# Cross-attention with an expert feed-forward, on one core: the first group's distance bins and the first tile's scores move ahead, and the later groups' distances and roots move into the tile loop

## The chip, the cores and the metric

The kernel runs on one core of a Trainium2 chip. The metric is the device time of one execution in microseconds. A core has TensorE (matrix products and transposes, into PSUM), VectorE, ScalarE, GpSimd and the SP engine, which here only issues transfers. The engines run side by side, each in its own program order, and wait for one another by semaphores.

## The reference, cut to what matters

```python
x = x + attention(layernorm(x), ctx, ctx, pos)       # x 32 x 64 x 128, 16 heads of 8
x = x + experts(layernorm(x))                        # 8 experts of 128 -> 512 -> 128, the best 2 of each token

def attention(query, key, value, positions, ...):
    scores = einsum('bhqd,bhkd->bhqk', Q, K) / SCALE
    diff = positions[:, :, None, :] - positions[:, None, :, :]
    dist = sqrt(sum(diff * diff, axis=-1))
    bins = clip((dist / MAX_DIST * DIST_BINS).astype(int32), 0, DIST_BINS)     # 5.0, 32
    attn = softmax(scores + dist_emb[bins].transpose(0, 3, 1, 2), axis=-1)
    ...
```

Every pair of positions of a sequence gets a bin of its distance, and each bin a bias per head, added to the scores.

## The kernel before

The 2048 tokens are 16 tiles of 128 (two sequences of 64 each) in 4 groups of 4 tiles; `g` is a group, `t` a tile. All engines are programmed by hand, in an order written out in the code; nothing is scheduled. A wait stands ahead of the instruction that needs it, and what comes behind it on that engine waits too. `link` adds a wait of an engine for its own last instruction.

*Projections.* Per group: transposes of the context (`ctx_transposes`, L1132) and of the normalised x (`x_transposes`, L1163), then `project_k` (L1139), `project_v` (L1152), `project_q` (L1172), each with an evacuation by ScalarE (`evac_ct`, `evac_k`, `values`, `evac_xt`, `evac_q`). VectorE makes the layer-norm statistics (L767, L770, L772), GpSimd the inverse deviation (`inverse_std`, L409), and VectorE the normalised rows (`normalise`, L780). SP spreads the keys of a group over a zeroed buffer KD with 8 transfers (`spread_keys`, L339).

*Bins.* Per group: differences of positions (L415 on GpSimd; group 0 on VectorE, L845), squares on ScalarE (`square`, L594), two sums and a clamp (`distances`, L421 to L423; group 0 on VectorE), the square root on ScalarE (`root`, L598), and five operations on VectorE (`negative_bins`, L787 to L791), of which L790 (`near`) and L791 (`binv`) are the last. `store_bins` (L295) writes them to DRAM, and for each tile `spread_bins` (L321) reads them back, broadcast over partitions, into BB. `one_hot` (L802) compares BB with the partition's bin.

*Tile loop.* TensorE adds the biases of tile t+2 from its one-hot (`biases`, L1219), its scores (`scores`, L1233, in two turns), transposes the probabilities of tile t (`p_transposes`, L1246) and forms their product with the values (`p_v`, L1258). VectorE takes the maximum (L884, mx) and subtracts it (L887, PR), makes the one-hot of tile t+2, divides by the sums and updates x (`after_attention`, L814 to L832; L826 writes AO). `add_bo` (L808) comes in tile 1. ScalarE takes the exponential (L661), copies the transposes (L668) and evacuates the transpose of the previous tile's AO (`aot`, L644, into AOT), which TensorE projects (L1272). Behind the tiles come the gate, the choice of experts and the experts.

The position and bin buffers share memory with the expert weights (in the rows `w_ei` and `w_eo` are differences, squared distances and roots as well); `early` is the transposed and the normalised rows.

## Time and profile before

| | |
|---|---|
| median of 3 runs | 214.26 us (214.04 to 214.47) |
| the profiled execution | 214.98 us |
| its span, first to last instruction | 213.0 us |
| TensorE busy in the span | 181.8 us (85%) |
| VectorE busy | 156.9 us (74%) |
| ScalarE busy | 109.9 us (52%) |
| GpSimd busy | 65.9 us (31%) |
| mean granted clock of TensorE | 0.946 |

Times in the rows further down are microseconds from the start of the span. A row of a timeline gives start, duration, engine, line, operation, output and inputs with their sizes and xcount, and in brackets how long the engine was idle ahead of it and who ended that. Consecutive instructions of one kind stand in one row. The span is 2.0 us shorter than the time of the same execution.

### The profile page before, as it was taken

How to read it: one execution, taken by the hardware profiler on the slowest of the kernel's cores; microseconds unless marked ns; L12 is line 12 of the kernel's file. 1: busy time of each engine (PE TensorE's matmuls, PEld its weight loads, DVE VectorE, ACT ScalarE, POOL GpSimd, SP SyncE). 2: the span in 40 equal slices, each digit the busy share in tenths (PEclk: the TensorE clock that was granted, in tenths of full speed). 3: DMA queues.
4: the chain of work that ended last, by engine and by line, in shares of the span. 5: the costliest groups of instructions: out<-in, count | busy, mean ns of one | idle time of the engine just before them, and what ended most of it. 6: DMA issues, size and time to landing. Idle time of an engine off the chain costs nothing.

```text
span 213.0 us, 6455 instructions
## 1 busy us (share of the span) xinstructions
PE 181.8 (85%) x2584; PEld 140.0 (66%) x2584; DVE 156.9 (74%) x413; ACT 109.9 (52%) x216; POOL 65.9 (31%) x120
## 2 busy tenths in 40 slices
PE   3768739888999999999999998999988775999981
PEld 2445317476877777777777665686772664899971
DVE  6499996899976797779677737987897741468465
ACT  3278854443344455445644579776701532977500
POOL 7353989000000200020002001528867674003400
PEclk9999996999699999999999999999999975599997
DMA  4993699318993848999300001100000022000007
GB/s 128 249 230 106 109 337 400 105 23 276 301 310 95 263 143 114 349 392 385 99 3 3 0 3 49 52 5 0 0 0 3 12 46 44 2 3 0 3 0 200
DMA packets 30438, 25.78 MB, mean 121 GB/s; under 512 B 8885, under 2 KB 24520, under 8 KB 30409
## 3 DMA queue, kind: packets, MB, share of 16 engines
q1 hardware_dynamic: 27032, 23.53, 37.7%
q10 hardware_dynamic: 3120, 1.31, 2.3%
q0 software_dynamic: 256, 0.52, 1.5%
q8 instruction: 21, 0.34, 0.6%
q14 instruction: 9, 0.07, 0.1%
HBM read 17.76 MB, written 2.36 MB: 94 GB/s over the span
## 4 chain that ended last, share of the span: by engine, by line
PE 51%; DVE 26%; ACT 7%; issue 6%; another core or an unknown queue 3%; POOL 2%; DMA 2%; SPq 1%; DVEq 1%; ACTq 0%
PE pair L1219 8%; PE pair L1233 6%; PE pair L1258 5%; PE pair L1246 5%; PE pair L1351 4%; PE pair L1303 4%; PE pair L1474 3%; DVE mx L884 3%; PE pair L1490 3%; PE pair L1503 3%; DVE PR L887 2%; DMA b_rows<-in_L_xattn_bv_dram 2%; ACT PR L661 2%; PE pair L1272 2%
## 5 line engine op out<-in xcount | busy, mean ns | idle before, releaser
L409 POOL TENSOR_TENSOR rstd<-vare,half_neg 128x4 f32<-128x4 f32 x8 | 9.9, 1241 | 99.0 <-DVE vare L836 90.3
L661 ACT ACTIVATE PR<-PR 128x1024 f32<-128x1024 f32 x16 | 16.9, 1056 | 24.9 <-DVE PR L887 24.9
L1219 PE MATMUL pair<-BD,OH 128*128 128x64 bf16 x768 | 26.6, 197 | 2.8 <-DVE OH L802 2.8
L1219 PEld LDWEIGHTS pair<-BD,OH 128*128 128x128 bf16 x768 | 26.1, 101 | 4.5 <-DVE BD L876 3.6
L668 ACT ACTIVATE PT<-pair 128x512 f32<-128x512 f32 x32 | 17.5, 595 | 18.5 <-PE pair L1246 18.4
L884 DVE TENSOR_REDUCE mx<-pair 128x16 f32<-128x1024 f32 x16 | 19.3, 1209 | 3.1 <-PE pair L1233 3.0
L1233 PE MATMUL pair<-KD,QT 64*64 64x256 f32 x256 | 21.4, 409 | 0.1
L1258 PEld LDWEIGHTS pair<-VD,PT 128*64 128x64 f32 x512 | 16.4, 138 | 6.9 <-issue 6.9
L1246 PE MATMUL pair<-ident,PR 128*128 128x128 f32 x128 | 17.8, 285 | 2.7 <-ACT PR L661 2.4
L887 DVE TENSOR_TENSOR PR<-pair,mx 128x1024 f32<-128x1024 f32 x16 | 19.6, 1224 | 0.5
L1246 PEld LDWEIGHTS pair<-ident,PR 128*128 128x128 f32 x128 | 14.9, 146 | 5.6 <-ACT PR L661 4.8
L1258 PE MATMUL pair<-VD,PT 128*64 128x18 f32 x512 | 18.1, 212 | 0.5 <-issue 0.5
L1351 PEld LDWEIGHTS pair<-w_go,SG 128*128 128x128 f32 x128 | 15.1, 192 | 3.3 <-issue 2.0
L1351 PE MATMUL pair<-w_go,SG 128*128 128x128 f32 x128 | 15.6, 276 | 0.9 <-DVE SG L948 0.7
L1303 PE MATMUL pair<-XN2T,w_gi 128*128 128x512 f32 x32 | 15.4, 596 | 0.3 <-ACT XN2T L657 0.3
L814 DVE TENSOR_TENSOR X<-X,pair 128x128 f32<-128x128 f32 x16 | 4.6, 287 | 14.4 <-PE pair L1272 14.3
L739 ACT ACTIVATE he<-pair,eb_exp 128x128 f32<-128x128 f32 x32 | 9.2, 369 | 10.0 <-remote 7.3
L687 ACT ACTIVATE GE<-pair,gb_exp 128x512 f32<-128x512 f32 x16 | 11.1, 694 | 5.5 <-PE pair L1303 5.4
L948 DVE SCALAR_TENSOR_TENSOR SG<-GE,GR 128x512 f32<-128x512 f32 x16 | 10.8, 687 | 4.0 <-ACT GR L688 3.8
L1474 PE MATMUL pair<-XG,w_ei 128*128 128x128 f32 x64 | 11.3, 335 | 2.6 <-DVE XG L1035 2.6
L802 DVE TENSOR_SCALAR OH<-BB,bin_id 128x2048 bf16<-128x2048 bf16 x16 | 12.0, 752 | 0.7 <-DMA BB<-bins_dram 0.7
L1474 PEld LDWEIGHTS pair<-XG,w_ei 128*128 128x128 f32 x64 | 10.3, 244 | 3.2 <-DVE XG L1035 2.9
(209 smaller groups left out, 364.6 us busy)
## 6 DMA issues: line engine op xcount, KB each, us to landing
BB<-bins_dram SPq DMA_DIRECT2D x16, 512.0 KB, 7.1
KD<-x2r SPq DMA_DIRECT2D x2, 2048.0 KB, 10.4
w_ei<-in_L_ffn_exp_wi_dram SPq DMA_DIRECT2D x8, 256.0 KB, 6.1
w_eo<-in_L_ffn_exp_wo_dram SPq DMA_DIRECT2D x8, 256.0 KB, 6.5
w_ei<-in_fside_BxSx_dram SPq DMA_DIRECT2D x8, 192.0 KB, 4.9
X<-in_x_dram SPq DMA_DIRECT2D x4, 256.0 KB, 6.9
KD<-KT SPq DMA_DIRECT2D x32, 32.0 KB, 2.7
x_dram<-XN SPq DMA_DIRECT2D x4, 256.0 KB, 2.8
```

The costliest lines, as they stand in the source:

```text
L661: nc.scalar.activation(PR[:, t % 2], PR[:, t % 2], ACT.Exp).then_inc(exp_done, 1)
L668: nc.scalar.activation(PT[:, t % 2, 4 * half:4 * half + 4, :].rearrange("p c n -> p (c n)"), PTP[half][:, :], ACT.Copy).then_inc(pt_ev, 1)
L802: nc.vector.tensor_scalar(OH[:, t % 2, :], BB[:, t % 4, :], bin_id[:, 0:1], None, ALU.is_equal).then_inc(oh_done, 1)
L884: link(nc.vector.reduce_max(mx[:, t % 2], rows, AX.XY))
L887: nc.vector.tensor_tensor(PR[:, t % 2].rearrange("p h (i k) -> p h i k", i=2), rows, mx[:, t % 2].unsqueeze(2).unsqueeze(3).broadcast_to([ ...
L1219: mm(o, OH[:, t % 2, i * P:(i + 1) * P], BD[:, s], start=(i8_ == 0 and s == 0), stop=False, skip_group_check=True)
L1233: last = mm(SPS[two + ih][b2 * L:(b2 + 1) * L, r * JH * L // 2:(r + 1) * JH * L // 2], QT[rows, g, q0:q0 + L], KD[rows, g % KBUF, :, q0 + ...
L1246: last = tr(PTP[half][:, c * P:(c + 1) * P], PR[:, t % 2, 2 * cc:2 * cc + 2, :].rearrange("p h k -> p (h k)"), ident[:, :])
L1258: last = mm(OPS[b2 * L:(b2 + 1) * L, c * VW:(c + 1) * VW], PT[:, t % 2, c, b2 * L:(b2 + 1) * L], VD[:, 2 * t + b2, c, :], start=True, stop ...
L1303: mm(SPS[n % 4][:, :], w_gi[:, c * P:(c + 1) * P], XN2T[:, GTOK * g:GTOK * (g + 1)], start=True, stop=True).then_inc(h_mm, 1)
L1351: last = mm(o[:, u * D:(u + 1) * D], SG[:, g % 2, c, u * P:(u + 1) * P], w_go[:, c, :], start=(c == 0), stop=(c == FC - 1))
L1474: last = mm(b[:, c * CAP:(c + 1) * CAP], w_ei[:, e, c * P:(c + 1) * P], XG[:, e * CAP:(e + 1) * CAP], start=True, stop=True)
```

## The change

SP loads the positions of group 0 first and the tables early, and stores group 0's bins between the third and the fourth key spread. The distance bins of group 0 come ahead of most projections on ScalarE and VectorE. On TensorE the scores of tile 0 come ahead of the projections of groups 1 to 3 that tile 0 does not need; the last x transposes and query projection move into the loop behind tile 2's scores. GpSimd waits for the second one-hot (oh_done at 2), then makes differences, squares and sums of groups 1 to 3. The square root becomes half the logarithm and an exponential. For groups 1 to 3 it stands in the tile loop, with three further bin operations, all on ScalarE; VectorE keeps two. The clamp of the squared distances goes; the logarithm has a bias of 1e-30 instead.

```diff
@@ -215,7 +216,7 @@
 LGB = [PTP[0], PTP[1], SPS[0], SPS[1]]
-KB, QB = [SPS[0], SPS[1], SPS[0], SPS[1]], [SPS[2], SPS[3], SPS[2], OPS]
+KB, QB = [SPS[0], SPS[1], SPS[3], SPS[2]], [SPS[2], OPS, MPS, MPS]
 CTP, XTP = (0, 1, 0, 0), (1, 1, 0, 1)
...
@@ -335,7 +337,7 @@
             sp.wait_ge(s_mm, TG * (g - KBUF + 1))
-        for j in range(JH):
+        for j in js:
             sp.dma_start(KD[j::JH, g % KBUF, j, :], KT[j::JH, g % KBUF, :]).then_inc(d_kd[g], 16)
...
@@ -343,26 +345,27 @@
+    load_pos(0)
     sp.dma_start(posT[:, :], pos.rearrange("b l c -> (b l c)").rearrange("(t n) -> t n", t=T)).then_inc(d_posq, 16)
-    load_pos(0)
+    load_x(0)
     for i, v in enumerate((bq, bk, bv)):
         sp.dma_start(brow[:, i, :], row(v)).then_inc(d_small, 16)
-    load_x(0)
-    load_x(1)
-    load_pos(1)
     load_cx(2)
-    load_x(2)
-    load_cx(3)
-    load_x(3)
-    spread_keys(0)
-    load_pos(2)
     sp.dma_start(tab[:, :], emb[0:NB, :].unsqueeze(1).broadcast_to([NB, JB, H])).then_inc(d_tab, 16)
     sp.dma_start(tab_last[:, :], emb[NB:NB + 1, :].broadcast_to([P, H])).then_inc(d_tab, 16)
+    load_x(1)
+    load_cx(3)
+    load_pos(1)
+    load_x(2)
+    load_x(3)
+    spread_keys(0, range(0, 3))
     store_bins(sp, 0)
-    load_pos(3)
+    spread_keys(0, range(3, JH))
     spread_bins(0)
+    load_pos(2)
     spread_bins(1)
     zero_keys(1)
+    load_pos(3)
     spread_bins(2)
...
@@ -412,15 +415,17 @@
         pool.wait_ge(d_pos[g], 32)
-        nc.gpsimd.tensor_tensor(df[:, ts], posq[:, ts, :].unsqueeze(2).broadcast_to([P, TG, L, 3]), posk[:, ts], ALU.subtract).then_inc(df_done[1], 1)
+        link(nc.gpsimd.tensor_tensor(df[:, ts], posq[:, ts, :].unsqueeze(2).broadcast_to([P, TG, L, 3]), posk[:, ts], ALU.subtract))
+    def squares(g):
+        link(nc.gpsimd.tensor_tensor(df[:, tiles(g)], df[:, tiles(g)], df[:, tiles(g)], ALU.mult))
...
         ts = tiles(g)
-        pool.wait_ge(sq_done, g + 1)
         link(nc.gpsimd.tensor_tensor(d2[:, ts], df[:, ts, :, 0], df[:, ts, :, 1], ALU.add))
-        link(nc.gpsimd.tensor_tensor(d2[:, ts], d2[:, ts], df[:, ts, :, 2], ALU.add))
-        nc.gpsimd.tensor_scalar(d2[:, ts], d2[:, ts], 1e-30, 1e30, ALU.max, ALU.min).then_inc(d2_done[1], 1)
+        nc.gpsimd.tensor_tensor(d2[:, ts], d2[:, ts], df[:, ts, :, 2], ALU.add).then_inc(d2_done[1], 1)
...
@@ -441,19 +448,21 @@
     inverse_std(0)
-    pool.wait_ge(posq_done, 1)
-    differences(1)
     pool.wait_ge(stats_ready, 2)
     inverse_std(1)
-    distances(1)
     pool.wait_ge(stats_ready, 3)
     inverse_std(2)
-    differences(2)
+    pool.wait_ge(posq_done, 1)
+    pool.wait_ge(oh_done, 2)
+    differences(1)
+    squares(1)
+    distances(1)
     pool.wait_ge(stats_ready, 4)
     inverse_std(3)
-    differences(3)
-    distances(2)
-    distances(3)
+    for g in range(2, NG):
+        differences(g)
+        squares(g)
+        distances(g)
     nc.gpsimd.memset(neg_alpha[:, :], -SELU_ALPHA)
...
@@ -553,7 +562,8 @@
     act.wait_ge(pool_const, WARM)
-    nc.scalar.activation(junk[:, :], lnalpha[:, :], ACT.Sqrt)
+    nc.scalar.activation(junk[:, :], lnalpha[:, :], ACT.Ln)
+    link, _n = chain(act, act_c)
...
@@ -590,49 +600,49 @@
     def square(g):
-        act.wait_ge(*by_maker(df_done, g))
+        act.wait_ge(df_done, g + 1)
         nc.scalar.activation(df[:, tiles(g)], df[:, tiles(g)], ACT.Square).then_inc(sq_done, 1)
...
     def root(g):
+        ts = tiles(g)
         act.wait_ge(*by_maker(d2_done, g))
-        nc.scalar.activation(dv[:, tiles(g)], d2[:, tiles(g)], ACT.Sqrt).then_inc(root_done, 1)
+        link(nc.scalar.activation(dv[:, ts], d2[:, ts], ACT.Ln, bias=shifts[:, 0:1]))
+        last = nc.scalar.activation(dv[:, ts], dv[:, ts], ACT.Exp, scale=0.5)
+        if g >= 1:
+            link(last)
+            link(nc.scalar.activation(dv[:, ts], dv[:, ts], ACT.Identity, scale=NB / MAX_DIST, bias=shifts[:, 1:2]))
+            link(nc.scalar.activation(rt[:, ts], dv[:, ts], ACT.Identity, bias=shifts[:, 2:3]))
+            last = nc.scalar.activation(sm[:, ts], rt[:, ts], ACT.Square, scale=MAX_DIST / NB)
+        last.then_inc(root_done, 1)
...
     evac_ct(0)
+    square(0)
     act.wait_ge(d_small, 48)
...
     evac_ct(1)
-    square(0)
+    act.wait_ge(pool_const, PART)
+    root(0)
     act.wait_ge(dve_const, BIASES)
...
     values(0)
-    root(0)
+    evac_k(1)
     evac_ct(2)
-    evac_k(1)
+    evac_xt(0)
     values(1)
-    square(1)
-    evac_xt(0)
+    evac_q(0)
     evac_k(2)
     evac_ct(3)
-    evac_q(0)
     values(2)
     evac_k(3)
-    root(1)
     evac_xt(1)
+    evac_q(1)
     values(3)
-    evac_q(1)
-    square(2)
-    evac_xt(2)
-    square(3)
-    evac_q(2)
-    root(2)
-    root(3)
-    nc.scalar.activation(junk[:, :], lnalpha[:, :], ACT.Exp)
-    evac_xt(3)
...
@@ -659,8 +669,9 @@
         nc.scalar.activation(PR[:, t % 2], PR[:, t % 2], ACT.Exp).then_inc(exp_done, 1)
-        if t == 0:
-            evac_q(3)
+        if t < 2:
+            evac_xt(2 + t)
+            evac_q(2 + t)
         if t >= 2:
...
@@ -669,7 +680,9 @@
             aot(t - 1)
-        if t == 0:
+        if 1 <= t < NG:
+            root(t)
+        if t == 1:
             store_bins(act, 1)
...
@@ -784,9 +797,10 @@
         dve.wait_ge(root_done, g + 1)
-        link(nc.vector.tensor_scalar(dv[:, ts], dv[:, ts], NB / MAX_DIST, 2.0 ** 23, ALU.mult, ALU.add))
-        link(nc.vector.tensor_scalar(rt[:, ts], dv[:, ts], -2.0 ** 23, None, ALU.add))
-        link(nc.vector.scalar_tensor_tensor(out=sm[:, ts], in0=rt[:, ts], scalar=(MAX_DIST / NB) ** 2, in1=rt[:, ts], op0=ALU.mult, op1=ALU.mult))
+        if g == 0:
+            link(nc.vector.tensor_scalar(dv[:, ts], dv[:, ts], NB / MAX_DIST, 2.0 ** 23, ALU.mult, ALU.add))
+            link(nc.vector.tensor_scalar(rt[:, ts], dv[:, ts], -2.0 ** 23, None, ALU.add))
+            link(nc.vector.scalar_tensor_tensor(out=sm[:, ts], in0=rt[:, ts], scalar=(MAX_DIST / NB) ** 2, in1=rt[:, ts], op0=ALU.mult, op1=ALU.mult))
         link(nc.vector.tensor_tensor(near[:, ts], sm[:, ts], d2[:, ts], ALU.is_gt))
...
@@ -842,30 +856,23 @@
     dve.wait_ge(d_pos[0], 32)
-    nc.vector.tensor_tensor(df[:, first], posq[:, first, :].unsqueeze(2).broadcast_to([P, TG, L, 3]), posk[:, first], ALU.subtract).then_inc(df_done[0], 1)
+    nc.vector.tensor_tensor(df[:, first], posq[:, first, :].unsqueeze(2).broadcast_to([P, TG, L, 3]), posk[:, first], ALU.subtract).then_inc(df_done, 1)
+    dve.wait_ge(pool_const, PART)
+    link(nc.vector.tensor_scalar(part_i[:, 1:2], part_i[:, 0:1], JB.bit_length() - 1, None, ALU.logical_shift_right))
+    link(nc.vector.tensor_copy(bin_f[:, :], part_i[:, 1:2]))
+    link(nc.vector.tensor_scalar(bin_id[:, :], bin_f[:, :], -1.0, None, ALU.mult))
+    link(nc.vector.reduce_sum(jmask[:, :], ident[:, :].rearrange("p (b j) -> p j b", j=JB), AX.X))
+    dve.wait_ge(sq_done, 1)
+    link(nc.vector.tensor_tensor(d2[:, first], df[:, first, :, 0], df[:, first, :, 1], ALU.add))
+    nc.vector.tensor_tensor(d2[:, first], d2[:, first], df[:, first, :, 2], ALU.add).then_inc(d2_done[0], 1)
     dve.wait_ge(bias_tr, 1)
...
     statistics(0)
-    dve.wait_ge(sq_done, 1)
-    link(nc.vector.tensor_tensor(d2[:, first], df[:, first, :, 0], df[:, first, :, 1], ALU.add))
-    link(nc.vector.tensor_tensor(d2[:, first], d2[:, first], df[:, first, :, 2], ALU.add))
-    nc.vector.tensor_scalar(d2[:, first], d2[:, first], 1e-30, 1e30, ALU.max, ALU.min).then_inc(d2_done[0], 1)
+    negative_bins(0)
     dve.wait_ge(d_wq, 16)
...
     normalise(0)
-    dve.wait_ge(pool_const, IDENT)
-    link(nc.vector.reduce_sum(jmask[:, :], ident[:, :].rearrange("p (b j) -> p j b", j=JB), AX.X))
-    negative_bins(0)
-    statistics(1)
-    statistics(2)
-    normalise(1)
-    statistics(3)
-    normalise(2)
-    dve.wait_ge(pool_const, PART)
-    link(nc.vector.tensor_scalar(part_i[:, 1:2], part_i[:, 0:1], JB.bit_length() - 1, None, ALU.logical_shift_right))
-    link(nc.vector.tensor_copy(bin_f[:, :], part_i[:, 1:2]))
-    link(nc.vector.tensor_scalar(bin_id[:, :], bin_f[:, :], -1.0, None, ALU.mult))
     dve.wait_ge(d_tab, 32)
...
@@ -874,9 +881,11 @@
         nc.vector.tensor_scalar(BD[:, :, :, j], tab_h[:, :, :], jmask[:, j:j + 1], None, ALU.mult).then_inc(dve_const, 1)
+    statistics(1)
     one_hot(0)
+    normalise(1)
     one_hot(1)
-    normalise(3)
+    statistics(2)
     for t in range(T):
...
@@ -886,12 +895,16 @@
                                 mx[:, t % 2].unsqueeze(2).unsqueeze(3).broadcast_to([P, H, 2, L // 2]), ALU.subtract).then_inc(sub_done, 1)
+        if t < 2:
+            normalise(2 + t)
+        if t == 0:
+            statistics(3)
         if t + 2 < T:
...
             after_attention(t - 2 if t >= 2 else None, t - 1)
-        if t + 1 < NG:
-            negative_bins(t + 1)
+        if 1 <= t < NG:
+            negative_bins(t)
         if t % TG == 1:
...
@@ -1157,18 +1170,20 @@
             pe.wait_ge(ct_ev, (2, 0, NG)[g])
+        elif g == 1:
+            pe.wait_ge(xt_ev, 1)
         else:
-            pe.wait_ge(xt_ev, g // 2 + 1)
+            pe.wait_ge(pt_ev, 2)
         for u in range(TG):
...
         pe.wait_ge(xt_ev, g + 1)
-        if g == 2:
-            pe.wait_ge(q_ev, 1)
+        if g in (1, 2):
+            pe.wait_ge(v_ev, 2 * (g + 2))
         if g == 3:
-            pe.wait_ge(v_ev, 2 * NG)
+            pe.wait_ge(q_ev, 3)
         mm(QB[g][:, :], w_q[:, :], XT[:, g % 2, :], start=True, stop=True).then_inc(q_mm, 1)
...
@@ -1179,28 +1194,23 @@
     project_k(0)
+    ctx_transposes(1)
     pe.wait_ge(perm_done, 2)
...
     last.then_inc(bias_tr, 1)
-    ctx_transposes(1)
     pe.wait_ge(d_wv, 16)
     project_v(0)
+    project_k(1)
     ctx_transposes(2)
-    project_k(1)
+    x_transposes(0)
     project_v(1)
-    project_k(2)
-    x_transposes(0)
-    ctx_transposes(3)
     pe.wait_ge(dve_const, WQ_SCALED)
     project_q(0)
+    project_k(2)
+    ctx_transposes(3)
     project_v(2)
     project_k(3)
-    x_transposes(1)
-    project_v(3)
-    project_q(1)
-    x_transposes(2)
-    project_q(2)
...
@@ -1273,12 +1285,15 @@
     scores(0, 0)
+    scores(0, 1)
+    x_transposes(1)
+    project_q(1)
+    project_v(3)
     biases(1)
-    scores(0, 1)
     scores(1, 0)
     scores(1, 1)
-    x_transposes(3)
-    project_q(3)
+    x_transposes(2)
+    project_q(2)
...
@@ -1321,6 +1336,9 @@
             out_project(t - 1)
+        if t == 0:
+            x_transposes(3)
+            project_q(3)
...
     def gate_correction():

```

**ScalarE, tiles 0 to 2 of the loop.** Before (`w_eo`, `w_ei` are the distances; PR the probabilities, PT their transposes):

```order
L661 ACTIVATE PR<-PR 128x1024 [waits sub_done]
L590 ACTIVATE QT<-pair,bcols 128x512 [waits q_mm]
L668 ACTIVATE PT<-pair 128x512 [waits p_tr] x2
L295 DMA bins_dram<-binv 64x4x64 [waits bins_done]
L295 DMA bins_dram<-binv 64x4x64
L661 ACTIVATE PR<-PR 128x1024 [waits sub_done]
L668 ACTIVATE PT<-pair 128x512 [waits p_tr] x2
L644 ACTIVATE AOT<-pair,bcols 128x128 [waits d_late,ao_tr]
L661 ACTIVATE PR<-PR 128x1024 [waits sub_done]
```

The same engine with the change, from the copies of tile 1's transposes to the exponential of tile 2:

```order
L679 ACTIVATE PT<-pair 128x512 [waits p_tr] x2
L654 ACTIVATE AOT<-pair,bcols 128x128 [waits d_late,ao_tr]
L610 ACT_TABLE_LOAD
L610 ACTIVATE w_eo<-w_ei,shifts 128x256 [waits d2_done_pool]
L611 ACT_TABLE_LOAD
L611 ACTIVATE w_eo<-w_eo 128x256 [waits act_c]
L614 ACTIVATE w_eo<-w_eo,shifts 128x256 [waits act_c]
L615 ACTIVATE w_eo<-w_eo,shifts 128x256 [waits act_c]
L616 ACTIVATE w_eo<-w_eo 128x256 [waits act_c]
L297 DMA bins_dram<-binv 64x4x64 [waits bins_done]
L297 DMA bins_dram<-binv 64x4x64
L671 ACTIVATE PR<-PR 128x1024 [waits sub_done]
```

Between the evacuation of AOT and the next exponential now stand two table loads and five linked activations, and in tile 1 the store of the bins, which stood in tile 0. Tiles 2 and 3 have the same piece without the store.

**VectorE, tile 1.** With the change (L893 is the maximum, L896 the subtraction, L793 the normalisation, L816 the one-hot of tile 3, L840 AO of tile 0, L804 and L805 near and binv of group 1, L822 add_bo):

```order
L893 TENSOR_REDUCE mx<-pair 128x16 [waits s_mm]
L896 TENSOR_TENSOR PR<-pair,mx 128x1024 [waits dve_c]
L793 TENSOR_SCALAR early<-X,mv,rstd 128x128 [waits xt_tr,rstd_done]
L793 TENSOR_SCALAR early<-X,mv,rstd 128x128 x3
L816 TENSOR_SCALAR OH<-BB,bin_id 128x2048 [waits s_mm,d_bb3]
L832 RECIPROCAL rsum<-pair 128x16 [waits pv_mm]
L840 TENSOR_TENSOR AO<-pair,rsum 128x128 [waits rsum_done]
L804 TENSOR_TENSOR w_eo<-w_eo,w_ei 128x256 [waits root_done]
L805 TENSOR_TENSOR binv<-w_eo 128x256 [waits dve_c]
L822 TENSOR_TENSOR X<-X,bo_b 128x512 [waits d_late]
L893 TENSOR_REDUCE mx<-pair 128x16 [waits s_mm,dve_c]
```

In the kernel before, the bins of group 1 stand in tile 0 and those of group 2 in tile 1, with five operations each. Now those of group 1 stand in tile 1, and the two that are left wait for root_done, with the maximum of tile 2 behind them.

## Rows read from the trace of the kernel before

**Rows 1.** The page: TensorE's granted clock in 40 slices of 5.3 us, in tenths.

```profile
PEclk9999996999699999999999999999999975599997
```

**Rows 2.** Timeline of TensorE, around the tiles 0 to 5.

```profile
32.34 2.21 PE L1219 MATMUL pair<-BD,OH 128*128 128x64 bf16 x48 [2.83 <-DVE OH L802]
...
40.54 1.12 PE L1172 MATMUL pair<-early,w_q 128*128 128x512 f32 x2 [0.69 <-ACT early L586]
...
47.08 1.09 PE L1246 MATMUL pair<-ident,PR 128*128 128x128 f32 x8 [0.58 <-ACT PR L661]
...
48.12 1.56 PE L1219 MATMUL pair<-BD,OH 128*128 128x64 bf16 x48
...
53.61 1.97 PE L1246 MATMUL pair<-ident,PR 128*128 128x128 f32 x8 [1.28 <-ACT PR L661]
...
66.24 1.04 PE L1246 MATMUL pair<-ident,PR 128*128 128x128 f32 x8
...
71.52 1.04 PE L1246 MATMUL pair<-ident,PR 128*128 128x128 f32 x8
```

**Rows 3.** Timeline of ScalarE and its DMA queue.

```profile
10.61 0.83 ACT L594 ACTIVATE w_eo<-w_eo 128x768 f32<-128x768 f32 x1
...
35.52 0.42 ACT L598 ACTIVATE w_eo<-w_ei 128x256 f32<-128x256 f32 x1 [2.63 <-POOL w_ei L423]
35.96 1.28 ACT L634 ACT_TABLE_LOAD   x1
37.25 0.20 ACT L634 ACTIVATE junk<-lnalpha 128x1 f32<-128x1 f32 x1
...
43.57 1.51 ACTq L295 DMA_DIRECT2D bins_dram<-binv  x2
45.97 1.06 ACT L661 ACTIVATE PR<-PR 128x1024 f32<-128x1024 f32 x1 [2.42 <-DVE PR L887]
...
48.74 0.37 ACT L644 ACTIVATE AOT<-pair,bcols 128x128 f32<-128x128 f32 x1
52.50 1.06 ACT L661 ACTIVATE PR<-PR 128x1024 f32<-128x1024 f32 x1 [3.38 <-DVE PR L887]
```

**Rows 4.** Timeline of VectorE.

```profile
8.02 0.96 DVE L845 TENSOR_TENSOR w_eo<-posq,w_ei 128x768 f32<-128x768 f32 x1 [2.23 <-DMA w_ei<-in_fside_BxSx_dram]
...
38.15 1.22 DVE L884 TENSOR_REDUCE mx<-pair 128x16 f32<-128x1024 f32 x1 [2.99 <-PE pair L1233]
...
47.00 0.28 DVE L787 TENSOR_SCALAR w_eo<-w_eo 128x256 f32<-128x256 f32 x1
...
48.26 0.53 DVE L790 TENSOR_TENSOR w_eo<-w_eo,w_ei 128x256 f32<-128x256 f32 x1
...
49.25 0.69 DVE L808 TENSOR_TENSOR X<-X,bo_b 128x512 f32<-128x512 f32 x1
49.98 1.22 DVE L884 TENSOR_REDUCE mx<-pair 128x16 f32<-128x1024 f32 x1
...
52.38 0.74 DVE L802 TENSOR_SCALAR OH<-BB,bin_id 128x2048 bf16<-128x2048 bf16 x1
...
53.56 0.27 DVE L826 TENSOR_TENSOR AO<-pair,rsum 128x128 f32<-128x128 f32 x1
```

**Rows 5.** Timeline of SP's DMA queue.

```profile
12.05 5.19 SPq L339 DMA_DIRECT2D KD<-KT  x8
...
19.95 2.31 SPq L295 DMA_DIRECT2D bins_dram<-binv  x2
```

**Rows 6.** Broadcasts into BB: the one issued at 46.5, and the page's median of 16.

```profile
L321 SPq DMA_DIRECT2D BB<-bins_dram x1: 569/569/569, 46.5 to 46.5; - x1
...
DMA to landing us min/median/max: 3.5/3.5/3.5
...
BB<-bins_dram SPq DMA_DIRECT2D x16, 512.0 KB, 7.1
```

**Rows 7.** Timeline of GpSimd: the differences of one group.

```profile
24.45 1.68 POOL L415 TENSOR_TENSOR w_eo<-posq,w_ei 128x768 f32<-128x768 f32 x1
```

## What the change was predicted to do

> **What bounds the kernel now.** I read the 40 slices first [rows 1]: TensorE's granted clock is below full in two of the early slices, and the rest of the start is made of waits. Then I followed TensorE through the attention tiles [rows 2]. The score work of tile 0 begins at 32.34, after 2.83 us idle that a one-hot of VectorE ended. From tile to tile I use the start of the eight probability transposes (L1246): 47.08 for tile 1, 53.61 for tile 2, 66.24 for tile 4 and 71.52 for tile 5. From tile 4 on TensorE has no gap worth the name: the next tile follows 5.28 us later, and it stays near that for the remaining tiles. So the start of tile 4's transposes, 66.24, is the reference: whatever the change does before it moves the end by the same amount, since behind it the program is the same and TensorE is full. The rows of 66.24 and 71.52 name no wait. Before it TensorE isn't full: 47.08 to 53.61 is 6.53 us, 1.25 more than 5.28, and the row of 53.61 shows 1.28 us of waiting for the exponential of ScalarE.
>
> Next the loop through the three other engines [rows 3, 4], which limits tiles 1 to 3. I write E(t) for the end of VectorE's subtraction (L887), where ScalarE starts the exponential of tile t. E(1) is 45.97 and E(2) 52.50. From E(t) ScalarE does the exponential, TensorE transposes, ScalarE copies and at 48.74 evacuates AOT(t-1), done at 49.11: 3.14 us after E(1). From the start of the reduction (49.98) to E(2) is 2.52 us. Before the reduction VectorE has the bins: near and binv (L790, L791) together take 48.26 to 49.25, 0.99 us, and add_bo takes 49.25 to 49.98, 0.73 us, once, in tile 1.
>
> **The change, part by part.**
>
> *Earlier bins and scores of tile 0.* SP stores the bins of group 0 at 19.95, behind eight key spreads that alone take 5.19 us [rows 5]. In the change the distance chain comes straight behind the differences (done at 8.02 + 0.96 = 9.0 [rows 4]; the loads ahead of them are ordered otherwise now, which I take as nothing): square 0.83, two adds of 256 elements like near's 0.53 each, Ln 0.42, a table load 1.28, Exp 0.42 [rows 3, 4], some 0.3 of hand-overs: 13.3. Then the five bin operations, 47.00 to 49.25 in a later group, 2.25 us: the bins end near 15.6. The store starts near 16, as only three key spreads stand ahead; with its two issues (2.31 us) and the other five spreads (5/8 of 5.19 = 3.2 us) BB(0) is issued near 21.5. A broadcast lands after 3.5 us at 46.5, after 7.1 in the median [rows 6], so BB(0) lands between 25 and 28.6, and I take 26. The constants, the table and the first statistics fit ahead of its landing. Tile 0's biases take 2.2 us (32.34 row) and its scores about as long, so they end near 31, and its reduction starts near 32, behind a second one-hot and a set of statistics, where it started at 38.15 [rows 4]: a lead of 6 us. The position load, the first of SP's queue now, can delay the transposes behind posT by up to 2 us; that is hidden, as TensorE waits for the one-hot.
>
> *What takes the lead back in tiles 0 and 1.* Between E(0) (near 34.5) and the reduction of tile 1 VectorE now has a normalisation of four instructions, one set of statistics and a one-hot whose BB(2) goes through the queue behind a 2 MB fill; before, it had the one-hot and the bins (0.74 and 2.25 us [rows 4]). Two of the new three are about as dear as what went; the fill in the queue decides, and I get the reduction at 39 and E(1) near 41.5, 4.4 ahead of 45.97. Then comes what only the change has: normalise(3) behind E(1) (to about 44, an estimate of 2 to 2.5 us for its four instructions), and ahead of tile 1's transposes on TensorE the last x transposes, their copy and the last projection: half of the 1.09 of eight transposes, then the 0.69 and 1.12 of row 40.54, 2.4 us [rows 2]. With the scores of tile 2 ahead of them until about 44.5, tile 1's transposes start near 47.0 (47.08 before) and AOT(0) ends near 49.2 (49.11 before). Bounds: 45 if nothing of this is in the way, 51 if BB(2) is 2 us later. I take 49.2: the lead is spent.
>
> *Roots in the tile loop.* root(g) for groups 1 to 3 now stands on ScalarE in tiles 1, 2, 3, behind AOT(t-1) and ahead of the exponential of t+1. As the order above shows, it issues two table loads and five activations, each waiting for the one before. A load took 1.28 us (35.96, and the next activation starts at 37.25, right at its end), a 128x256 activation 0.42 [rows 3], a hand-over between linked instructions 0.04 as on VectorE: 2 x 1.28 + 5 x 0.42 + 0.2 = 4.9 us. Bounds: 4.7 without hand-overs, 5.6 if a bias column and the wait add 0.15 to each. What it takes from VectorE (three bin operations of group g, 47.00 to 48.26) is 1.3 us per group. But VectorE's two remaining operations wait for it, and the reduction of t+1 stands behind them. So this is a chain without cover: AOT(t-1) end, root 4.9, near and binv 1.0, reduction and subtraction 2.5, then E(t+1), and 3.1 later the end of AOT(t), where it begins again. One round is 11.5 us against 5.3 to 6.6 before. Before, the root was one activation and done ahead; ScalarE's idle 3.38 us ahead of the exponential at 52.50 [rows 3] is too short for 4.9 + 1.0 + 2.5.
>
> The Trainium skill (ScalarE: Activation LUTs, What ACT_TABLE_LOAD costs) puts a switch at 1.28 us plus 1.38 of drain. The rows show the 1.28 and no drain. By the page the six loads would cost 8.3 us more, the time would be 243 instead of 235, an estimate from that page.
>
> *Bins of group 1 arrive late.* They are needed for one_hot(4), which stands on VectorE right behind E(2), with the sums of tile 1 behind it. Before: ScalarE issues the store at 43.57, BB(4) is issued at 46.5, 2.9 later, and lands after 3.5 us [rows 3, 6], at 50.0, ahead of the one-hot at 52.38 [rows 4]. Now the bins exist only after root(1): their end is 49.2 + 4.9 + 1.0 = 55.1, BB(4) lands at 55.1 + 2.9 + 3.5 = 61.5, while E(2) is 55.1 + 0.7 + 2.5 = 58.3. VectorE stands 3.2 us; AO(1) ends at 61.5 + 1.45 (52.38 to the end of L826 at 53.83) = 63.0, AOT(1) at 63.7 (a transpose, a copy), instead of 58.3 + 3.1 = 61.4.
>
> *GpSimd's distances.* They start once one_hot(1) is done, near 31, behind one rstd: differences 1.68 [rows 7], squares of the same 768 elements (not in the trace; I take the same, at most double), and two adds of a third of the elements each, at most 1.7 together: group 1 by 38, groups 2 and 3 by 44 and 49. They are wanted at 49.2, 63.7 and 76. They cost nothing, and even twice as long is covered.
>
> **The sum.** AOT(1) end 63.7; root 68.6; bins 69.6; E(3) = 72.1. AOT(2) end: 3.1 later, and 0.9 more since TensorE has stood idle and takes the transposes at 1.97 instead of 1.09 us, as at 53.61 after a wait [rows 2]: 76.1. Root 81.0, bins 82.0, E(4) = 84.5, tile 4's transposes 1.1 later (52.50 to 53.61): 85.6. Against 66.24 that is +19.4. At tile 4 TensorE again starts after a long idle: transposes +0.9 and biases +0.6 (2.21 against 1.56) on the now full engine, +1.5. Sum +20.9. The profiled execution took 214.98 (span 213.0 plus 2.0); its time would be 235.9. The median of the runs is 214.26, so 235.2.
>
> **The rivals.**
> *A, one table set* (0.10): Ln and Exp served by one set, the loads gone. The Trainium skill (ScalarE: Activation LUTs, Table sets) says ln then exp needs one load, as one set has both. The order shows a load ahead of each, and the rows show that each load of the order ran. Without the six loads the three rounds are 7.7 us shorter: 227.5.
>
> *B, dearer switches or a later start* (0.10): something more per switch (1.3 us each gives 8), or BB(2) to BB(4) late by 2 to 4 us, or TensorE at the lower clock through all of tiles 1 to 3. 240 to 244.
>
> *C, faster* (0.07): the lead of tile 0 survives. The place is the gap ahead of the exponential in tiles 1 to 3. It decides if root(t) ends before VectorE gets to near(t), that is if it is hidden behind the one-hot and the sums of tile t-1 (1.4 us): then the rounds are VectorE's, each 1.3 us shorter than before, and the lead of 4 to 6 us stays: 208 to 210. Against it: 4.9 us of root by rows that were measured twice.
>
> *D, no change* (0.03): the lead and the roots cancel, 214; it would take a root of 1 to 2 us.
>
> **How the numbers follow.** My own forecast has 0.70: 235, its own range 230 to 241 (E(1) and AOT(0) -4 to +2; root 4.7 to 5.6, three times, -0.6 to +2; the cold starts 0 to +4). The range 226 to 241 takes in A and leaves out C, D and most of B, near 0.2. A change under 0.2% can't be told from none here. Faster 0.07, same 0.02, slower 0.91.
>
> **What the profile of after would show.** Six table loads inside tiles 1 to 3; the reduction of tile 0 near 32; the exponentials of tiles 1, 2, 3, 4 near 41.5, 58, 72, 84.5; near(t) waiting for ScalarE 3 to 5 us in each; the one-hot of tile 4 waiting for BB about 3 us; TensorE idle some 5 us in each of tiles 2 to 4, a granted clock below 1 there, and 5.3 us a tile from tile 4 on. I am wrong if the loads aren't executed, if roots run ahead of the sums, or if tile 4's transposes start before 80.

## The result and the profile after

With the change the kernel takes 241.56 us (240.48 to 245.08, 10 runs); the kernel before took 214.95 us (214.04 to 217.21, 10 runs) beside it. The ratio is 1.1223 with a 95% interval of 1.1167 to 1.1279. The forecast was 235.0, with a range of 226 to 241: the direction and the main chain were right, one cost was missing, the loss was larger (+26.6 us instead of +20.9), and the time lies 0.6 us outside the range. Medians here are of all runs; a few runs of each version are 1.5% or more above its fastest, and the ratios and the table of pieces further down leave these out. The profiled execution took 242.55 us with a span of 240.4 us.

The page of the profile after. The first row is busy time by engine, the second TensorE's granted clock in 40 slices, now of 6.0 us:

```profile
PE 188.2 (78%) x2584; PEld 144.9 (60%) x2584; DVE 152.1 (63%) x403; ACT 122.3 (51%) x231; POOL 66.5 (28%) x123
...
PEclk9999979979557595899999999999999996779997
```

TensorE is busy for 188.2 us and no longer 181.8. From 60 to 102 us (the 11th to the 17th slice) the granted clock is at 0.5 to 0.8 in six of seven slices, where it was full before [rows 1]; its mean over these 42 us is 0.68, and TensorE is busy for 24.4 of them, against 1.00 and 40.8 before. I take this lower clock as a consequence of the gaps that the next views show: it is 0.93 from 52 to 60 us and 0.50 from 60 to 66, where TensorE is busy for 0.8 us, and with the early roots (an experiment below), where those gaps are gone, the page shows 9 in every slice from the 10th to the 32nd.

TensorE, the probability transposes (L1256 now) of tiles 0 to 5. These rows answer [rows 2]:

```profile
42.25 1.04 PE L1256 MATMUL pair<-ident,PR 128*128 128x128 f32 x8
...
52.15 1.53 PE L1256 MATMUL pair<-ident,PR 128*128 128x128 f32 x8
...
65.24 1.97 PE L1256 MATMUL pair<-ident,PR 128*128 128x128 f32 x8 [7.41 <-ACT PR L671]
...
80.06 1.97 PE L1256 MATMUL pair<-ident,PR 128*128 128x128 f32 x8 [4.53 <-ACT PR L671]
...
92.85 1.97 PE L1256 MATMUL pair<-ident,PR 128*128 128x128 f32 x8 [5.76 <-ACT PR L671]
...
100.07 1.04 PE L1256 MATMUL pair<-ident,PR 128*128 128x128 f32 x8
```

Tile 1 starts 5.1 us later than before, tile 2 11.6, tile 4 26.6 (92.85 against 66.24). Behind tile 4 almost nothing is added: the span is 27.4 us longer in all, so the rest of the program gives 0.8 us. Each long gap is put down to ScalarE's exponential. So the next view is ScalarE, from AOT(0) to the exponential of tile 2 (it answers [rows 3]):

```profile
54.22 0.37 ACT L654 ACTIVATE AOT<-pair,bcols 128x128 f32<-128x128 f32 x1
54.61 1.28 ACT L610 ACT_TABLE_LOAD   x1
55.90 0.51 ACT L610 ACTIVATE w_eo<-w_ei,shifts 128x256 f32<-128x256 f32 x1
56.43 1.28 ACT L611 ACT_TABLE_LOAD   x1
57.72 0.42 ACT L611 ACTIVATE w_eo<-w_eo 128x256 f32<-128x256 f32 x1
...
58.71 0.63 ACT L615 ACTIVATE w_eo<-w_eo,shifts 128x256 f32<-128x256 f32 x1
59.38 0.54 ACT L616 ACTIVATE w_eo<-w_eo 128x256 f32<-128x256 f32 x1
61.01 1.34 ACTq L297 DMA_DIRECT2D bins_dram<-binv  x2
64.13 1.06 ACT L671 ACTIVATE PR<-PR 128x1024 f32<-128x1024 f32 x1 [4.21 <-DVE PR L896]
```

The two loads and five activations stand between AOT(0) (54.22) and the exponential of tile 2 (64.13), 5.3 us without a gap. The exponential then waits 4.21 us for VectorE. VectorE itself (it answers [rows 4]):

```profile
27.53 0.75 DVE L816 TENSOR_SCALAR OH<-BB,bin_id 128x2048 bf16<-128x2048 bf16 x1 [5.38 <-DMA BB<-bins_dram]
28.20 1.11 DVE L793 TENSOR_SCALAR early<-X,mv,rstd 128x128 f32<-128x128 f32 x4
...
33.86 1.22 DVE L893 TENSOR_REDUCE mx<-pair 128x16 f32<-128x1024 f32 x1
...
36.25 3.64 DVE L793 TENSOR_SCALAR early<-X,mv,rstd 128x128 f32<-128x128 f32 x4
...
44.45 4.43 DVE L793 TENSOR_SCALAR early<-X,mv,rstd 128x128 f32<-128x128 f32 x4
...
49.74 0.29 DVE L840 TENSOR_TENSOR AO<-pair,rsum 128x128 f32<-128x128 f32 x1
59.95 0.50 DVE L804 TENSOR_TENSOR w_eo<-w_eo,w_ei 128x256 f32<-128x256 f32 x1 [9.91 <-ACT w_eo L616]
...
67.71 0.75 DVE L816 TENSOR_SCALAR OH<-BB,bin_id 128x2048 bf16<-128x2048 bf16 x1 [3.62 <-DMA BB<-bins_dram]
```

VectorE stands 9.91 us for the root before near(1), then runs near, binv, add_bo, the reduction and the subtraction (to 64.1), and stands 3.62 us more for the bins of tile 4. The waits of the first 95 us, by total (waiting instruction, releaser, us in total, times, longest):

```profile
DVE w_eo L804 <- ACT w_eo L616: 24.0, 3, 9.9
...
DVE OH L816 <- DMA BB<-bins_dram: 11.5, 3, 5.4
PE pair L1192 <- DMA posT<-in_fside_BxSx_dram: 7.6, 1, 7.6
```

24.0 us of VectorE's time go into three waits for root(t), 11.5 us into three waits for BB. The last row is TensorE's wait for the positions at the start. GpSimd at the same time (it answers [rows 7]):

```profile
35.00 1.69 POOL L418 TENSOR_TENSOR w_eo<-posq,w_ei 128x768 f32<-128x768 f32 x1
36.77 1.47 POOL L422 TENSOR_TENSOR w_eo<-w_eo 128x768 f32<-128x768 f32 x1
38.31 0.63 POOL L427 TENSOR_TENSOR w_ei<-w_eo 128x256 f32<-128x256 f32 x1
39.03 0.78 POOL L428 TENSOR_TENSOR w_ei<-w_ei,w_eo 128x256 f32<-128x256 f32 x1
...
42.36 1.68 POOL L418 TENSOR_TENSOR w_eo<-posq,w_ei 128x768 f32<-128x768 f32 x1
44.12 1.47 POOL L422 TENSOR_TENSOR w_eo<-w_eo 128x768 f32<-128x768 f32 x1
```

The distances of groups 1, 2 and 3 end at 39.8, 47.2 and 52.4, long before their roots. Nothing waits for them. But two rows of VectorE above lie beside them: the four instructions of normalise(2) take 3.64 us (36.25) and those of normalise(3) 4.43 us (44.45), where the same four take 1.11 us at 28.20, with GpSimd idle. The experiments show that the second of these two rows holds the step that failed.

### The profile page after: what moved, and what is told of

Same layout as the page of the kernel before. It is cut to its first block, busy times and chain, and to the rows that moved or that the text cites. A ratio compares the mean times of both kernels' runs of the same rounds, so it can differ in the third digit from the quotient of the medians.

```text
span 240.4 us, 6466 instructions
## 1 busy us (share of the span) xinstructions
PE 188.2 (78%) x2584; PEld 144.9 (60%) x2584; DVE 152.1 (63%) x403; ACT 122.3 (51%) x231; POOL 66.5 (28%) x123
## 4 chain that ended last, share of the span: by engine, by line
PE 42%; DVE 18%; ACT 15%; DMA 10%; SPq 6%; issue 5%; another core or an unknown queue 2%; DVEq 0%; ACTq 0%
DMA BB<-bins_dram 7%; PE pair L1256 5%; PE pair L1229 5%; PE pair L1369 4%; PE pair L1318 4%; PE pair L1268 3%; PE pair L1243 3%; DVE mx L893 3%; PE pair L1492 3%; PE pair L1508 3%; DVE PR L896 3%; SPq L341 2%; PE pair L1521 2%; ACT PR L671 2%
## 5 line engine op out<-in xcount | busy, mean ns | idle before, releaser
L1256 PE MATMUL pair<-ident,PR 128*128 128x128 f32 x128 | 20.1, 308 | 18.5 <-ACT PR L671 18.2
L1229 PE MATMUL pair<-BD,OH 128*128 128x64 bf16 x768 | 28.8, 203 | 3.1 <-DVE OH L816 3.1
L1229 PEld LDWEIGHTS pair<-BD,OH 128*128 128x128 bf16 x768 | 28.2, 105 | 4.2 <-issue 3.9
L1256 PEld LDWEIGHTS pair<-ident,PR 128*128 128x128 f32 x128 | 16.9, 160 | 22.1 <-ACT PR L671 19.6
L1243 PE MATMUL pair<-KD,QT 64*64 64x256 f32 x256 | 22.6, 425 | 0.2
L896 DVE TENSOR_TENSOR PR<-pair,mx 128x1024 f32<-128x1024 f32 x16 | 19.6, 1224 | 0.5
L816 DVE TENSOR_SCALAR OH<-BB,bin_id 128x2048 bf16<-128x2048 bf16 x16 | 11.9, 747 | 12.2 <-DMA BB<-bins_dram 12.1
L893 DVE TENSOR_REDUCE mx<-pair 128x16 f32<-128x1024 f32 x16 | 19.4, 1211 | 0.1
L804 DVE TENSOR_TENSOR w_eo<-w_eo,w_ei 128x256 f32<-128x256 f32 x4 | 2.0, 500 | 24.1 <-ACT w_eo L616 24.0
L828 DVE TENSOR_TENSOR X<-X,pair 128x128 f32<-128x128 f32 x16 | 4.6, 285 | 13.9 <-PE pair L1284 13.8
L1492 PE MATMUL pair<-XG,w_ei 128*128 128x128 f32 x64 | 10.4, 315 | 2.7 <-DVE XG L1048 2.7
```

What stands on the lines that cost most here:

```text
L816: nc.vector.tensor_scalar(OH[:, t % 2, :], BB[:, t % 4, :], bin_id[:, 0:1], None, ALU.is_equal).then_inc(oh_done, 1)
L893: link(nc.vector.reduce_max(mx[:, t % 2], rows, AX.XY))
L896: nc.vector.tensor_tensor(PR[:, t % 2].rearrange("p h (i k) -> p h i k", i=2), rows, mx[:, t % 2].unsqueeze(2).unsqueeze(3).broadcast_to([ ...
L1229: mm(o, OH[:, t % 2, i * P:(i + 1) * P], BD[:, s], start=(i8_ == 0 and s == 0), stop=False, skip_group_check=True)
L1243: last = mm(SPS[two + ih][b2 * L:(b2 + 1) * L, r * JH * L // 2:(r + 1) * JH * L // 2], QT[rows, g, q0:q0 + L], KD[rows, g % KBUF, :, q0 + ...
L1256: last = tr(PTP[half][:, c * P:(c + 1) * P], PR[:, t % 2, 2 * cc:2 * cc + 2, :].rearrange("p h k -> p (h k)"), ident[:, :])
```

## The experiments

All were run beside the kernel before, whose medians in the batches were 214.2 to 215.0 us. Versions of different batches are compared by their times only where they lie further apart than about 2 us; for smaller differences I go by the traces, one execution of each version. I write "tile 4" for the start of the probability transposes of tile 4: 66.24 before, 92.85 with the change.

**One table set.** By the chain of the prediction, every load stands on it. One line is added ahead of the first logarithm:

```
+nc.scalar.preload_act_table_set("natural_log_exp_and_others")
 nc.scalar.activation(junk[:, :], lnalpha[:, :], ACT.Ln)
```

> The change as it is, with one table set that holds logarithm and exponential loaded at the start, so that none of the six loads in tiles 1 to 3 remains (nor the one of group 0). Chain theory: root(g) stands without cover between AOT(t-1) and the bins of group g, so each of the three rounds gets shorter by the two loads, 2.57 us, and the start by up to 1.3 us: 7.7 to 9 us less than the change, 233 to 234. If a transfer or GpSimd's distances were what the rounds really wait for, the loads were hidden and the time stays within 2 us of the change. The wait of tile 4's one-hot for its broadcast should stay about 3.6 us, as both ends move together.

233.3 us (ratio 1.099, 1.087 to 1.1109). ScalarE in tile 1:

```profile
51.45 0.36 ACT L655 ACTIVATE AOT<-pair,bcols 128x128 f32<-128x128 f32 x1
51.70 0.51 ACT L611 ACTIVATE w_eo<-w_ei,shifts 128x256 f32<-128x256 f32 x1
...
53.91 0.56 ACT L617 ACTIVATE w_eo<-w_eo 128x256 f32<-128x256 f32 x1
```

The root is 2.8 us long instead of 5.3, and tile 4 starts at 81.97, 10.9 us earlier; 8.3 us of it are left in the time. Seven loads of 1.28 us are gone, 9.0 us: the six of the loop and one in the first group's root (at 13.88, with the change). From the end of AOT(0) to tile 4, where the six stand, it is 30.2 us instead of 38.3: 8.1 us for six loads of 1.28 (7.7). So each costs about what its row says. The other 2.8 us are ahead of AOT(0). The one-hot of tile 3 takes 2.18 us here (45.83), beside GpSimd, and 0.74 with the change: the instruction that meets GpSimd changes with every shift.

**GpSimd's distances held back.** The distances of group 1 wait for the fourth one-hot, which stands behind normalise(3):

```
+pool.wait_ge(stats_ready, 4)
+inverse_std(3)
 pool.wait_ge(posq_done, 1)
-pool.wait_ge(oh_done, 2)
+pool.wait_ge(oh_done, 4)
 differences(1)
...
```

> The change as it is, with GpSimd's distances held until the fourth one-hot instead of the second, and the last inverse deviation ahead of them. Port theory (VectorE's normalisations of tiles 0 and 1 took 3.64 and 4.43 us beside GpSimd's two-input operations, and 1.11 where GpSimd was idle): they take 1.1 us each again, AOT(0) ends 4 to 5 us sooner, but group 1's distances are then done only 5 us behind the fourth one-hot, near 50 to 51, so root(1) may wait 1 us for them: 3 to 5 us less than the change, 237 to 238. If the normalisations are slow for another reason (the transposes they follow, the cold TensorE), nothing changes in them and root(1) only gets later: 242 to 244.

239.82 us (1.1262, 1.1122 to 1.1401). VectorE:

```profile
35.53 1.10 DVE L793 TENSOR_SCALAR early<-X,mv,rstd 128x128 f32<-128x128 f32 x4
...
40.78 0.75 DVE L816 TENSOR_SCALAR OH<-BB,bin_id 128x2048 bf16<-128x2048 bf16 x1 [2.75 <-DMA BB<-bins_dram]
...
43.84 1.11 DVE L793 TENSOR_SCALAR early<-X,mv,rstd 128x128 f32<-128x128 f32 x4
...
55.73 1.83 DVE L805 TENSOR_TENSOR binv<-w_eo 128x256 bf16<-128x256 f32 x1
57.48 1.96 DVE L822 TENSOR_TENSOR X<-X,bo_b 128x512 f32<-128x512 f32 x1
```

Both normalisations are back at 1.1 us, and AOT(0) ends at 49.82, 4.8 us earlier than with the change and near the 49.2 of the forecast. But now binv takes 1.83 us instead of 0.50 and add_bo 1.96 instead of 0.69, since GpSimd's instructions run beside them. A part of the cost went from one victim to the next. Tile 4 starts at 89.03, 3.8 us earlier; the median is 1.7 us lower, but the ratio isn't (1.1262 against 1.1223), so the medians alone don't show the gain.

The row of 40.78 shows which of the two normalisations counts. normalise(2) is 2.5 us shorter, and VectorE then stands 2.75 us for BB(2): from E(0) to E(1) it is 8.3 us here and 8.2 with the change. normalise(3) is 3.3 us shorter, and nothing takes its place: from E(1) to the end of AOT(0) it is 5.9 us here and 10.1 with the change.

**Sums before the one-hot in tile 2.** In tile 2 alone, `after_attention` stands ahead of `one_hot(4)`:

```
-if t + 2 < T:
+if t + 2 < T and t != 2:
     one_hot(t + 2)
 if t >= 1:
     after_attention(t - 2 if t >= 2 else None, t - 1)
+if t == 2:
+    one_hot(t + 2)
```

> The change as it is, but in tile 2 VectorE does the sums of tile 1 ahead of tile 4's one-hot, so that AO(1) no longer waits for the broadcast BB(4). Chain theory: AOT(1) then follows the copies of tile 2 directly, 67.8 + 0.4 instead of 70.1, and all behind it moves by 1.9 to 2.3 us: 239.3 to 239.7. If the late broadcast is hidden behind the cold TensorE anyway, the time doesn't change.

240.24 us (1.1298, 1.1175 to 1.1422); tile 4 at 90.16, 2.7 us earlier. AOT(1) no longer waits for BB(4): it starts at 67.06, 3.6 us after its exponential (63.45), where the change needs 5.6 (64.13 to 69.75). The exponential itself is 0.7 us earlier than with the change (63.45 against 64.13), which this edit can't have made, and from AOT(1) to tile 4 it is 23.1 us in both. The median can't tell 240.2 from 241.6, the trace can: the late bins of group 1 are worth 2.0 us.

**Roots early.** With one table set, root(t+1) stands right behind the exponential of t, and the bins of t+1 in tile t, as before:

```
 nc.scalar.activation(PR[:, t % 2], PR[:, t % 2], ACT.Exp).then_inc(exp_done, 1)
+if t + 1 < NG:
+    root(t + 1)
...
-if 1 <= t < NG:
-    root(t)
```

> The change with one table set and with root(g), the two bin operations and the store one tile earlier: root(g) directly behind the exponential of tile g-1 (0, 1, 2), so that it no longer waits for AOT. Chain theory: the round AOT, root, bins, reduction, exponential is cut; a round is then exponential 1.1, root 2.8, bins 1.0, reduction and subtraction 2.5, at most 7.4 us instead of 12.8 to 15.5, so tile 4 starts 15 to 20 us sooner than in the change and the time is 218 to 226. If what costs in the change is ScalarE's work as such and not its place, the gain over the change is that of one table set alone, 8 to 9 us: 233.

221.06 us (1.0317, 1.0153 to 1.0482). Tile 4 starts at 70.27, 11.7 us earlier than with one table set alone. Nothing of the root is left out, so these 11.7 us are the place behind AOT(t-1), of the root and of the bins and the store that follow it. The normalisations still take 3.63 and 4.61 us.

**The loop placement alone, in the kernel before.** The square roots of groups 1 to 3, the five bin operations and the store of group 1's bins move into the loop, behind AOT(t-1); start and GpSimd stay:

```
-root(1)
...
-root(2)
-root(3)
...
+if 1 <= t < NG:
+    root(t)
```

> The kernel before with one part of the change alone: the square roots of groups 1 to 3 in the tile loop behind AOT(t-1), bins and store with them (five operations on VectorE), order and GpSimd as before. The second load of each pair stands behind the root and is covered by VectorE. Chain theory: AOT(0) 49.1, root 1.7, bins 2.25, add_bo 0.7, reduction and subtraction 2.5, E(2) 56.3; BB(4) lands near 59.6, AOT(1) 61.8; E(3) 68.3, E(4) 78.8; with a cold TensorE 15 us more than before: 228 to 231. If the loss of the change comes mostly from its new start and GpSimd's place, this kernel is within 5 us of the kernel before.

229.62 us (1.0817, 1.0682 to 1.0952), as expected. ScalarE in tile 1:

```profile
46.59 1.28 ACT L598 ACT_TABLE_LOAD   x1
47.89 0.42 ACT L598 ACTIVATE w_eo<-w_ei 128x256 f32<-128x256 f32 x1
```

The root with its load takes 1.72 us and three operations more stand on VectorE, but it is the same chain, and the one-hot of tile 4 stands 3.59 us for its bins. Tile 4 starts at 77.77, 11.5 us later than before: the place alone makes this much, even with a cheap root.

**Everything off the loop.** One table set, the position loads and GpSimd's distances moved to the start, root(1) and root(2) ahead of a copy of x, root(3) behind the first exponential:

```
 evac_k(3)
+root(1)
+root(2)
+store_bins(act, 1)
 evac_xt(1)
```

> The change with everything of the later groups taken off the tile loop: one table set; the positions of groups 2 and 3 loaded ahead of the key spreads; GpSimd's distances from the first inverse deviation on, so that they run while VectorE waits 5.4 and 2.5 us for the first two broadcasts; roots 1 and 2 on ScalarE in its 7 us gap ahead of tile 0, root 3 behind the first exponential; the two bin operations of groups 1 to 3 on VectorE ahead of the second one-hot and in tiles 0 and 1. Chain theory with the port theory: no round waits for a root and the normalisations of tiles 0 and 1 take 1.1 us each, so tile 1's transposes start near 48 and tile 4's near 64 (before 66.2): 211 to 213, the first version below the kernel before. If the lead of tile 0 is lost in any case (to the broadcasts and the last projections), tile 4 starts where it did or later: 214 to 218.

221.96 us (1.0418, 1.028 to 1.0556): a miss of 9 us or more for the two theories together, and 4 us above the other case. From tile 1 on the tiles follow each other in 5.3 to 5.6 us, but the first starts at 50.87. VectorE at the start:

```profile
19.71 4.81 DVE L794 TENSOR_SCALAR early<-X,mv,rstd 128x128 f32<-128x128 f32 x4
...
30.00 4.83 DVE L794 TENSOR_SCALAR early<-X,mv,rstd 128x128 f32<-128x128 f32 x4 [0.92 <-POOL rstd L412]
```

normalise(0) and normalise(1) now take 4.8 us each: GpSimd's differences and squares (16.0 to 26.0 and from 29.9 on) stand beside them. The cost had only moved to a place where everything waits for x. ScalarE's part has its share too: exp(0) runs at 45.54, though VectorE was done near 41.4, behind the copies and roots that stand ahead of it.

**Only GpSimd early.** The change with GpSimd's distances and the position loads at the start, and the roots left in the loop:

```
+pool.wait_ge(posq_done, 1)
+for g in (1, 2):
+    differences(g)
+    squares(g)
+    distances(g)
 pool.wait_ge(stats_ready, 2)
 inverse_std(1)
...
```

> The change with GpSimd's distances and the position loads early (as in the version that takes all off the loop), the roots left in the tile loop with their table loads. Port theory: the normalisations of tiles 0 and 1 take 1.1 us each instead of 3.6 and 4.4, and unlike the version that holds the distances to the fourth one-hot nothing in tile 1 collides with GpSimd: AOT(0) ends near 49.5 instead of 54.6 and the time is 4 to 5.5 us below the change, 236 to 237.5. If the distances merely slow down VectorE's early operations instead, less than 2 us are gained.

243.36 us (1.1417, 1.1287 to 1.1546): a miss, nothing is gained. Tile 4 starts at 92.48, where the change has it (92.85). The normalisations of tiles 0 and 1 take 1.11 us, those of groups 0 and 1 take 4.82 and 4.86. The sum over the four is 11.9 us against 10.3 with the change, and they stand in front of tile 0: E(0) is at 39.7 instead of 36.3. From E(0) to the end of AOT(0) it is then 14.9 us instead of 18.3, so what was gained behind E(0) had been lost ahead of it.

**A quieter place, roots one tile later.** One table set; the distances of group 1 behind normalise(2), those of the others behind the one-hots of tiles 1 and 2; root(t) directly behind the exponential of t:

```
-pool.wait_ge(oh_done, 2)
+pool.wait_ge(xn_done, 3)
 differences(1)
...
 for g in range(2, NG):
+    pool.wait_ge(oh_done, g + 2)
     differences(g)
```

> The change with one table set, GpSimd's distances of group 1 behind the normalisation of tile 0 (those of groups 2 and 3 behind the one-hots of tiles 1 and 2), and root(t) of ScalarE directly behind the exponential of t instead of behind AOT(t-1). The two theories, that the chain of AOT, root, bins and reduction makes the +26.6 us and that GpSimd's operations lengthen VectorE's normalisations, are put together here. If both hold: the normalisations of tiles 0 and 1 take 1.1 to 2 us for four, no exponential waits for a root, tile 1's transposes start near 47 and tile 4's near 65 to 67: 213 to 217 us. If the early root alone counts and GpSimd's place does nothing, it comes out as with the early roots of e4: 221. If the start of the change itself (projections in the loop, the order of ScalarE) holds tiles 0 and 1 up, 219 to 222 with normal normalisations.

229.33 us (1.071, 1.0656 to 1.0764), where 213 to 217 was expected. The normalisations take 1.11 and 1.10 us, as meant. But the one-hot of tile 4, and near and binv of group 2 look like this:

```profile
59.36 0.75 DVE L818 TENSOR_SCALAR OH<-BB,bin_id 128x2048 bf16<-128x2048 bf16 x1 [6.04 <-DMA BB<-bins_dram]
...
60.83 1.40 DVE L806 TENSOR_TENSOR w_eo<-w_eo,w_ei 128x256 f32<-128x256 f32 x1
62.26 1.59 DVE L807 TENSOR_TENSOR binv<-w_eo 128x256 bf16<-128x256 f32 x1
```

The bins of group 1 are ready at 49.6 (43.5 before), as their own near took 1.59 us at 47.21 beside GpSimd and the root stands behind the exponential of tile 1; the store is issued at 51.53, and the one-hot of tile 4 stands 6.04 us for them. The distances of group 3, held back behind a one-hot, then meet near and binv of group 2 (1.40 and 1.59 us at 60.83 and 62.26). That makes the bins of group 2 late, on which SP's queue waits, and the one-hot of tile 6 loses 3.81 us to BB. The deadline of a set of bins is two tiles, a store and a broadcast ahead of the tile that reads them.

**The form alone.** The kernel before with one table set, logarithm and exponential, and three bin operations on ScalarE. Start, GpSimd's order and the places stay, and root(3) stands behind the exponential of tile 1:

```
-nc.scalar.activation(dv[:, tiles(g)], d2[:, tiles(g)], ACT.Sqrt).then_inc(root_done, 1)
+link(nc.scalar.activation(dv[:, ts], d2[:, ts], ACT.Ln))
+last = nc.scalar.activation(dv[:, ts], dv[:, ts], ACT.Exp, scale=0.5)
...
 root(2)
-root(3)
-nc.scalar.activation(junk[:, :], lnalpha[:, :], ACT.Exp)
```

> The kernel before with the form of the root alone: one table set, logarithm and exponential, three bin operations of groups 1 to 3 on ScalarE; start, GpSimd and places stay (root(3) goes behind the exponential of tile 1, since it is five activations now). If the placement alone makes the loss, this costs at most the 2 us by which root(1) and root(2) hold up the copies of x behind them, and gives back 1.3 us of VectorE in each of tiles 0 to 2: 212.5 to 216. If the form itself is dear (the linked activations, ScalarE's share of the bins), 217 or more.

211.55 us (209.93 to 215.69) against 214.31: ratio 0.989, 0.9843 to 0.9937. This version beats both kernels. TensorE's transposes start at 46.51, 51.86, 57.18 and 62.60 in tiles 1 to 4: tile 4 is 3.6 us ahead of before. VectorE in tile 1:

```profile
46.53 0.52 DVE L805 TENSOR_TENSOR w_eo<-w_eo,w_ei 128x256 f32<-128x256 f32 x1
47.08 0.52 DVE L806 TENSOR_TENSOR binv<-w_eo 128x256 bf16<-128x256 f32 x1
47.52 0.68 DVE L823 TENSOR_TENSOR X<-X,bo_b 128x512 f32<-128x512 f32 x1
```

Two operations, not five, stand ahead of add_bo, and neither waits, since root(2) was made at 32.74. So the form of the change, once it needs no table loads, is a gain; with one table set its place and the new start are the loss. A part of the lead is lost again: at 84.68 the one-hot of tile 10 stands 2.71 us for BB, which SP issues behind eight key spreads, and the last tile is 2.3 us ahead, not 3.6.

**The form, spread over the tiles.** As above, with root(2) and root(3) behind the exponentials of tiles 1 and 2 and their bins in tiles 2 and 3:

```
-if t + 1 < NG:
-    negative_bins(t + 1)
+if t in (0, 2, 3):
+    negative_bins(max(t, 1))
```

> As f2, with root(2) and root(3) behind the exponentials of tiles 1 and 2, and the bins of groups 2 and 3 in tiles 2 and 3, where they are needed only in tiles 6 and 10. Tile 1, in which VectorE has the bins of a group and add_bo ahead of the reduction (6.53 us against 5.28 in the full tiles), loses 2.25 us of VectorE's work: if VectorE's order is what makes tile 1 long, tile 4's transposes start 1 to 2.5 us ahead of 66.24 and the time is 212 to 213.5. If another engine ends it, 214 to 215.5.

219.07 us (1.0242, 1.0179 to 1.0304). Tiles 1 to 4 start at 46.04, 51.15, 56.74 and 62.01, each 0.4 to 0.7 us ahead of the form alone. Then tile 5 starts at 75.12:

```profile
66.09 0.75 DVE L816 TENSOR_SCALAR OH<-BB,bin_id 128x2048 bf16<-128x2048 bf16 x1 [5.23 <-DMA BB<-bins_dram]
```

The one-hot of tile 6 stands 5.23 us for its bins. SP's queue shows why (the store of group 2; the 2 MB fill and BB(6) follow at 54.59 and 55.25):

```profile
53.23 1.31 SPq L296 DMA_DIRECT2D bins_dram<-binv  x2
```

I had put the bins of group 2 one tile later, as one_hot(8) in tile 6 reads them first. But SP's program has their store ahead of the 2 MB fill and of BB(6). The store waited until 53.23 (before: 49.37), and with it everything behind it: BB(6) is issued 5.3 us later than with the form alone (49.90), and its one-hot starts 5.2 us later (66.09 against 60.85). The deadline of the bins isn't their first reader, it is the queue in which their store stands.

**The form, with the keys of group 3 one tile later.** One edit to the version of the form alone, for the wait at 84.68:

```
-if t in (7, 9):
+if t in (7, 10):
     spread_keys(2 + t // 9)
```

> f2 with the key spreads of group 3 one tile later in the SP program, behind the broadcast of the bins of tile 10 instead of behind that of tile 9. In f2 the lead of 3.6 us of tile 4 shrinks to 2.3 at the last tile, since the one-hot of tile 10 waited 2.71 us (84.68) for a broadcast that stands behind eight key spreads. If the queue's order is the cause, that wait goes and the last tile's transposes start 1 to 2.7 us earlier: ratio to before 0.976 to 0.985, 209 to 211 us. If the transfers themselves are late (their bytes, not their place), or the keys of group 3 now come late for tile 12, it stays at 0.989 or goes above it.

212.82 us (0.99, 0.9857 to 0.9944): no gain in time. Tile 10's one-hot no longer waits, that of tile 11 does (2.30 us at 88.98), and the last tile starts 0.9 us earlier than with the form alone (121.05 against 122.00). The eight issues take 5.85 us of the queue here and 6.13 there.

**Early roots without GpSimd's distances.** The experiment of the early roots, with each group's differences, squares and sums replaced by one memset. The bins of groups 1 to 3 are left out by this (all are the same):

```
-link(nc.gpsimd.tensor_tensor(d2[:, ts], df[:, ts, :, 0], df[:, ts, :, 1], ALU.add))
-nc.gpsimd.tensor_tensor(d2[:, ts], d2[:, ts], df[:, ts, :, 2], ALU.add).then_inc(d2_done[1], 1)
+nc.gpsimd.memset(d2[:, ts], 1.0).then_inc(d2_done[1], 1)
...
```

> e4 with GpSimd's differences, squares and sums of groups 1 to 3 left out: each group is one memset of the squared distances, so the bins of these groups are all the same and only those of group 0 are computed. e4 took 221.1 us, 6.5 more than before, with normalisations of 3.63 and 4.61 us for four instructions and a binv of 1.83. Theory one: these 6.5 us are GpSimd's instructions in VectorE's way. Then the normalisations take 1.1, binv 0.5, tile 1's transposes start 4 to 6 us earlier than 53.81, and the time is 213 to 216. Theory two: they are the start of the change itself (the last projections inside the loop, BB of tiles 0 and 1 waited for on VectorE). Then the normalisations still fall to 1.1, but TensorE's tiles 0 and 1 hardly move, and it takes 218 to 221.

215.47 us (1.0067, 1.0019 to 1.0115), against 221.06 (1.0317) with the distances. VectorE:

```profile
34.74 1.11 DVE L792 TENSOR_SCALAR early<-X,mv,rstd 128x128 f32<-128x128 f32 x4
...
40.62 0.75 DVE L815 TENSOR_SCALAR OH<-BB,bin_id 128x2048 bf16<-128x2048 bf16 x1 [3.37 <-DMA BB<-bins_dram]
...
44.76 1.11 DVE L792 TENSOR_SCALAR early<-X,mv,rstd 128x128 f32<-128x128 f32 x4
```

Tile 4 starts at 66.26, 4.0 us earlier than with them, which is where it started before. So without GpSimd's distances nothing is left of the loss at tile 4. Not all of the 4.0 us is VectorE beside GpSimd, though: tile 0's reduction is 1.1 us earlier here than with the distances (32.35 against 33.42), before GpSimd's first difference, and in that version root(1) waited 1.77 us for the distances themselves (at 39.40), of which 0.66 reached VectorE. The other bins don't shorten the part behind tile 4: it takes 146.4 us, 146.8 before. And the early start is worth nothing even then: its lead of 5.8 us at tile 0's reduction (32.35 against 38.15) meets a wait of 3.37 us for BB(2) at 40.62 and the last projections.

## Why the prediction was right in kind and too low

**Where the 26.6 us are.** Three experiments take the change back one piece after another, and the pieces can be read off at tile 4:

| | us | tile 4 | the piece |
|---|---|---|---|
| the change | 241.6 | 92.85 | |
| one table set | 233.3 | 81.97 | loads: 10.9 at tile 4, 8.3 in time |
| and early roots | 219.3 | 70.27 | place of the roots: 11.7, 14.0 |
| and no distances on GpSimd | 215.2 | 66.26 | GpSimd's distances: 4.0, 4.1 |
| before | 214.2 to 215.0 | 66.24 | start: 0.0, 0 to 2.5 |

The pieces depend on their order, since a wait that is taken out uncovers another, and the times come from batches of their own, so that each piece in time is good to 1 or 2 us. By the ratios (1.0317 and 1.0067) GpSimd's piece is 5.4 us, and the version without its distances is still 0.2 to 1.1% slower than before.

**The step that failed** is "What takes the lead back in tiles 0 and 1", with the term of "2 to 2.5 us for its four instructions", and "They cost nothing" of GpSimd's distances. I looked only at who waits for GpSimd, not at what it does to VectorE beside it. The trace of before had it already. Its normalisations take 1.66, 2.46 and 2.25 us at 21.12, 24.52 and 32.91, all beside GpSimd; the last two are:

```profile
24.52 2.46 DVE L780 TENSOR_SCALAR early<-X,mv,rstd 128x128 f32<-128x128 f32 x4 [0.34 <-POOL rstd L409]
...
32.91 2.25 DVE L780 TENSOR_SCALAR early<-X,mv,rstd 128x128 f32<-128x128 f32 x4
```

I took these as the price of the instruction, and they were the price of the company, which the change makes denser. The profiled time (242.55) is 6.6 us above the 235.9 of the sum, and the rows say where:

- E(0) came at 36.3 instead of 34.5, 1.8 us, as BB(0) came 1.5 later than the 26 that I took. The store of the bins is issued at 18.07 and not near 16 (before it was 19.95 [rows 5]), and BB's median to landing is 7.7 us, 7.1 before [rows 6].
- From E(0) to the end of AOT(0) it was 18.3 us instead of 14.7, 3.6 us. With the distances held back it is 14.2, and 14.9 with GpSimd early. So this excess is GpSimd's distances beside VectorE. It splits into E(0) to E(1), 8.2 instead of 7.0, which is BB(2) and stays at 8.3 with the distances held back, and E(1) to AOT(0), 10.1 instead of 7.7, with normalise(3) at 4.43 us; that part is 5.9 when they are held back. Without the collision my 7.7 was 1.8 us too long; the collision adds 4.2.
- From AOT(0) on it was 38.3 us to tile 4 instead of 36.4, 1.9 us, of which the three roots are 1.2 (5.31 each instead of 4.9).
- Behind tile 4 it was 0.7 us less than the sum has.

The distances beside VectorE are therefore worth about 4 of the 6.6 us.

How the four instructions of normalise(2) come to 3.64 us can be read in the two timelines. It begins at 36.25. GpSimd's instructions end at 36.69, 38.24, 38.94 and 39.81, and the four end within 0.1 us of these. normalise(3) is the same: it ends at 48.88, and the fourth of GpSimd's instructions from 44.12 on ends at 48.81. Each instruction of VectorE lets one of GpSimd's go by; four quick ones beside differences and squares cost as much as these. The Trainium skill (SBUF — State Buffer, Who interferes with whom) has this rule: GpSimd and the second pair of VectorE's ports exclude each other for a whole instruction, which concerns VectorE's fast modes and operations with two inputs in SBUF. The runs agree for the distances. normalise, w_q (1.57 us at 18.27 of the run with everything off the loop, 0.27 with the change), binv and add_bo are slowed; the reduction and the subtraction, which read PSUM, stay at 1.22 us (42.06 and 43.31 with the change), and the statistics at 0.86 (36.01 of the quieter place), each with one input in SBUF at most. The short inverse deviation of GpSimd is another matter: the one-hot at 41.39 takes its usual 0.75 us beside the one at 41.37.

**Steps that held.** Tile 0's reduction at 33.86 (predicted 32), the root at 5.31 us (4.9, bounds 4.7 to 5.6), the rounds E(2) to E(3) 14.8 and E(3) to E(4) 12.8 (13.8 and 12.4), BB(4) issued 2.8 us after the bins' end (2.9), the one-hot of tile 4 waiting 3.62 us (3.2), AOT in each round right ahead of the root, transposes at 1.97 us after each gap, the tail +0.8 (+1.5), and all six loads executed.

**The rivals.** A, one table set, is not what the kernel does, but preloading by hand gives 233.3. The Trainium skill (ScalarE: Activation LUTs, Table sets) says that ln then exp needs one load; here the automatic placement loaded a set ahead of each of them, and one load was enough only when the common set was named. In the same page's section on the cost of a load, the 1.38 us of drain has no counterpart: in the rows at 54.61 to 57.72 each activation starts at the end of its load, and seven loads taken out gave 8.3 us, where 1.28 and 1.38 together would make 18.6. That the time came near that page's 243 was a coincidence, since the missing microseconds lay elsewhere. B named dearer switches, late BB or a low clock as the ways to 240 and more. Of these only late broadcasts had a part in it, BB(0) with the 1.8 us and BB(2) with the 1.2, and the largest reason, GpSimd beside VectorE, was not among the rivals. C and D did not occur.

What stays open is how much of the first 1.8 us (BB(0)) is the reordered loads. The distances of group 0 were ready at 11.67, but their root starts at 13.37, since the copy of the second context transposes (12.87) stands ahead of it on ScalarE and waited for TensorE, which had waited 7.62 us for posT at the start. The prediction took that wait as hidden. No run undid the order of the loads alone.

## What to carry to other kernels

Before work goes into a loop, write down the chain that it joins and the deadline of its result in every queue, the issue queue of the stores too. Here the logarithm and the exponential of one table set made the kernel 1.1% faster (0.9843 to 0.9937) near the old places; behind AOT, in the change with one table set, it is 10% slower, and 8% slower with the square root alone moved there. And when an idle engine is given two-input work, ask not only who waits for it but what runs beside it. Here GpSimd's "hidden" distances cost VectorE 5.9 us of longer normalisations with the change (2.5 of them in normalise(2), hidden behind the wait for BB(2); the 3.3 of normalise(3) are the part that showed), 7.5 when they were moved to the start, and 2.6 in binv and add_bo when they were held back.

## What the runs showed of the hardware

- Four f32 tensor_scalar instructions of VectorE from SBUF, 128x128 each, take 1.1 us alone and 3.6 to 4.9 us beside GpSimd's two-input instructions; a 128x256 operation with two inputs in SBUF takes 0.50 alone and 1.4 to 1.9 beside them, a bf16 one-hot 0.74 and up to 2.18. Reductions and subtractions from PSUM are unaffected. GpSimd itself is slowed by 0.5 us at most (differences 1.67 to 1.98 us, squares 1.47 to 1.99).
- A table load takes 1.28 us, and the next activation starts directly behind it.
- A 128x256 activation takes 0.42 us, with a bias column 0.51 (55.90); the last two of the root take 0.63 and 0.54, which the runs don't explain. Linked ones follow within 0.04 us. This is the 0.4 us by which the root was over the 4.9.
